# Gram blocks of a DLRM tower in three float32r passes, with x2 and the diagonal split into high and low parts

## The diff under test

- A Gram block becomes three float32r passes, high x high, low x high and high x low. ScalarE copies `x2t` into a high part `x2h` and the fields `x0t` into `x0h`, VectorE subtracts to get `x2l` and `x0l`, and ScalarE builds two diagonals, `diagh` and `diagl`, in place of one. In the first chunk of a tile two of the Gram blocks sit two and one slots later.
- `prod` keeps only the first of ScalarE's four groups; the other three go in turn to two places of `later`. ScalarE waits for the fold that read a place before it writes it again.
- `w2` comes in 13 pieces, each behind a `pairs` load of chunks 3 and 4, and not as one load behind chunk 2. The MLP's weights come in 7 portions behind the `pairs` loads of chunk 5, and not together behind chunk 3.
- The last tile's result is made as one row (1 x 128) instead of a column (128 x 1) and stored so.

```diff
 def gram_at(c):
-    return (2, 5, 8, 11) if c == 0 else (7, 10, 13, 16)
+    return (2, 5, 10, 12) if c == 0 else (7, 10, 13, 16)
...
+W2_PARTS = 13
+W2_WITH = (3, 4)
+TOP_WITH = 5
+LATER = 2
+X0_HIGH_AT = 17
+X0_LOW_AT = 18
+X2_HIGH_AT = (16, 6)
+X2_LOW_AT = (18, 7)
...
-        prod = sb("prod", [P, 2, 2, GF * NA * P])
+        prod = sb("prod", [P, 2, 2, GF * P])
+        later = sb("later", [P, LATER, 2, GF * P])
         x2t = sb("x2t", [P, 2, UNITS, P])
-        diag = sb("diag", [P, 2, UNITS, FC, UB])
+        x2h = sb("x2h", [P, 2, UNITS, P], F32R)
+        x2l = sb("x2l", [P, 2, UNITS, P], F32R)
+        x0h = sb("x0h", [P, 4, UNITS, GATHERS], F32R)
+        x0l = sb("x0l", [P, 4, UNITS, GATHERS])
+        diagh = sb("diagh", [P, 2, UNITS, FC, UB], F32R)
+        diagl = sb("diagl", [P, 2, UNITS, FC, UB], F32R)
...
+        def later_at(q, a):
+            return ((NA - 1) * q + a - 1) % LATER
+
+        def folded(v):
+            return (NA + 1) * (v // (NA - 1)) + v % (NA - 1) + 1
...
+            def w2_part(v):
+                fs = slice(FIELDS // W2_PARTS * v, FIELDS // W2_PARTS * (v + 1))
+                sp.dma_start(w2[:, fs, :], t_w2[:, fs, :]).then_inc(s_w2, LAND)
...
                     sp.dma_start(pairs[:, i, :], pair_of(n, i)).then_inc(s_pair[i], LAND)
+                    if n in W2_WITH and PAIRS * (n - W2_WITH[0]) + i < W2_PARTS:
+                        w2_part(PAIRS * (n - W2_WITH[0]) + i)
+                    if n == TOP_WITH:
+                        top_part(i)
...
-                if n == 2:
-                    sp.dma_start(w2[:, :, :], t_w2).then_inc(s_w2, LAND)
...
-                        nc.gpsimd.tensor_tensor(part[:, :, 0:wide], part[:, :, 0:wide],
-                                                part[:, :, a * wide:(a + 1) * wide], ALU.add
+                        nc.gpsimd.tensor_tensor(part, part, later[:, later_at(q, a), :, :], ALU.add
                                                 ).then_inc(s_fold, 1)
...
             def gram_of(g, s):
-                pe.wait_ge(s_x2t, 2 * g + s // 2 + 1)
+                pe.wait_ge(s_x2h, 2 * g + s // 2 + 1)
+                pe.wait_ge(s_x2l, 2 * g + s // 2 + 1)
                 if s == 0:
                     pe.wait_ge(s_diag, g + 1)
                 emptied("gram", g, s)
-                nc.tensor.matmul(ring("gram", g, s)[:, 0:FC * UB], x2t[:, g % 2, s, :],
-                                 diag[:, g % 2, s, :, :].rearrange("p f b -> p (f b)"),
-                                 start=True, stop=True).then_inc(s_gram_ps, 1)
+                for m, (x, d) in enumerate(((x2h, diagh), (x2l, diagh), (x2h, diagl))):
+                    mm = nc.tensor.matmul(ring("gram", g, s)[:, 0:FC * UB], x[:, g % 2, s, :],
+                                          d[:, g % 2, s, :, :].rearrange("p f b -> p (f b)"),
+                                          start=(m == 0), stop=(m == 2))
+                mm.then_inc(s_gram_ps, 1)
...
-                last_layer(t)
+                pe.wait_ge(s_h2, t)
+                for n in range(HID2 // P):
+                    mm = nc.tensor.matmul(ps_mlp[0:1, 0:P], top3[:, n:n + 1], h2[:, n, :],
+                                          start=(n == 0), stop=(n == HID2 // P - 1))
+                mm.then_inc(s_y_ps, 1)
...
+                a = ON_ACT.index(k)
+                if a > 0 and (NA - 1) * q + a - 1 >= LATER:
+                    act.wait_ge(s_fold, folded((NA - 1) * q + a - 1 - LATER))
+                to = later[:, later_at(q, a), :, :] if a else prod[:, q % 2, :, :]
...
+            def take_x0h(n):
+                act.wait_ge(*x0t_there(n))
+                wait(act, s_x0l, n)
+                nc.scalar.copy(x0h[:, :, :, :], x0t[:, n % 3, :, :, :]).then_inc(s_x0h, 1)
+
+            def take_x2h(g, h):
+                act.wait_ge(s_x2t, 2 * g + h + 1)
+                if h == 0:
+                    wait(act, s_gram_ps, UNITS * (g - 1))
+                nc.scalar.copy(x2h[:, g % 2, 2 * h:2 * h + 2, :], x2t[:, g % 2, 2 * h:2 * h + 2, :]
+                               ).then_inc(s_x2h, 1)
...
                 for b in (2 * part, 2 * part + 1):
-                    ins = nc.scalar.mul(diag[:, g % 2, :, :, b].rearrange("p s (j k) -> p j s k", j=4),
-                                        x0t[:, g % 3, :, :, :], mask[:, b:b + 1])
+                    for to, src in ((diagh, x0t[:, g % 3, :, :, :]), (diagl, x0l[:, :, :, :])):
+                        ins = nc.scalar.mul(
+                            to[:, g % 2, :, :, b].rearrange("p s (j k) -> p j s k", j=4),
+                            src, mask[:, b:b + 1])
...
-            for s in range(UNITS):
-                take_gram(ALL - 1, s)
+            take_gram(ALL - 1, 0)
+            take_gram(ALL - 1, 1)
+            take_x2h(ALL - 1, 1)
+            take_gram(ALL - 1, 2)
+            take_gram(ALL - 1, 3)
...
+            def take_x0l(n):
+                dve.wait_ge(s_x0h, n + 1)
+                wait(dve, s_diag, n)
+                nc.vector.tensor_tensor(x0l[:, :, :, :], x0t[:, n % 3, :, :, :],
+                                        x0h[:, :, :, :].bitcast(F32), ALU.subtract
+                                        ).then_inc(s_x0l, 1)
+
+            def take_x2l(g, h):
+                dve.wait_ge(s_x2h, 2 * g + h + 1)
+                place_of = slice(2 * h, 2 * h + 2)
+                nc.vector.tensor_tensor(x2l[:, g % 2, place_of, :], x2t[:, g % 2, place_of, :],
+                                        x2h[:, g % 2, place_of, :].bitcast(F32), ALU.subtract
+                                        ).then_inc(s_x2l, 1)
```

More of the change, by code:

```diff
@@ L181, in build @@
         y = sb("y", [P, 1])
+        y_row = sb("y_row", [1, P])
         ps_ring = [bank(f"ps_ring{i}") for i in range(RING)]
@@ L220, in build @@
         s_x2t = sem("s_x2t")
+        s_x2h = sem("s_x2h")
+        s_x2l = sem("s_x2l")
+        s_x0h = sem("s_x0h")
+        s_x0l = sem("s_x0l")
         s_diag = sem("s_diag")
@@ L278, in _, with top_part @@
         def _(sp):
+            def w2_part(v):
+                fs = slice(FIELDS // W2_PARTS * v, FIELDS // W2_PARTS * (v + 1))
+                sp.dma_start(w2[:, fs, :], t_w2[:, fs, :]).then_inc(s_w2, LAND)
+            def top_part(v):
+                if v == 0:
+                    sp.wait_ge(s_zeros, 1)
+                if v < 3:
+                    pieces = ((top1[:, v, :], t_top1[P * v:P * v + P, :]),)
+                elif v < 5:
+                    k = slice(2 * (v - 3), 2 * (v - 3) + 2)
+                    pieces = ((top2[:, k, :],
+                               t_top2.rearrange("(k p) n -> p k n", p=P)[:, k, :]),)
+                elif v == 5:
+                    pieces = ((top1c[0:CTX, :], t_top1[3 * P:3 * P + CTX, :]), (top3[:, :], t_top3))
+                else:
+                    pieces = ((b1[:, :], t_b1), (b2[:, :], t_b2))
+                for dst, src in pieces:
+                    sp.dma_start(dst, src).then_inc(s_top, LAND)
             def load_rows(n, pairs_of):
@@ L304, in _ @@
             sp.dma_start(ws[:, :, :], t_wu).then_inc(s_w0, LAND)
-            sp.dma_start(prod[0:ROWS, 0, 0, 0:PAIRS * P],
+            sp.dma_start(later[0:ROWS, 0, :, :].rearrange("p a b -> p (a b)")[:, 0:PAIRS * P],
                          t_wl.rearrange("p i m -> p (i m)")).then_inc(s_w0, LAND)
@@ L345, in fold @@
                 part = prod[:, q % 2, :, :]
-                wide = GF * P
                 at = (NA + 1) * q
@@ L528, in _ @@
                         if t == 1 and SLOTS * c + u == L3_AT:
-                            pe.wait_ge(s_w2, LAND)
-                            pe.wait_ge(s_top, LAND * 6)
+                            pe.wait_ge(s_w2, LAND * W2_PARTS)
+                            pe.wait_ge(s_top, LAND * 9)
                         tail(t, SLOTS * c + u)
@@ L578, in products @@
                         n = f - GF * k
-                        at = GF * ON_ACT.index(k) + n
-                        ins = nc.scalar.mul(prod[:, q % 2, i, P * at:P * at + P],
+                        ins = nc.scalar.mul(to[:, i, P * n:P * n + P],
                                             ring("y", j, i)[:, P * n:P * n + P],
@@ L587, in spread_fields @@
                     act.wait_ge(*x0t_there(g))
+                    act.wait_ge(s_x0l, g + 1)
                     wait(act, s_gram_ps, UNITS * (g - 1))
                 for b in (2 * part, 2 * part + 1):
-                    ins = nc.scalar.mul(diag[:, g % 2, :, :, b].rearrange("p s (j k) -> p j s k", j=4),
-                                        x0t[:, g % 3, :, :, :], mask[:, b:b + 1])
+                    for to, src in ((diagh, x0t[:, g % 3, :, :, :]), (diagl, x0l[:, :, :, :])):
+                        ins = nc.scalar.mul(
+                            to[:, g % 2, :, :, b].rearrange("p s (j k) -> p j s k", j=4),
+                            src, mask[:, b:b + 1])
                 if part == len(DIAG_AT) - 1:
@@ L630, in tail @@
                     wait(act, s_out, LAND * (t - 1))
```

(29 more changed lines are left out.)

## The computation

```python
def cin(inputs, f0, f1, f2):                  # inputs: (1024, 39, 16), gathered rows of 39 tables
    x0 = xk = inputs
    outs = []
    for W in (f0, f1, f2):
        z = jnp.einsum('bfd,bgd->bfgd', x0, xk).reshape(b, f * g, d)
        cur = jnp.einsum('bpd,pm->bmd', z, W) # 128 rows each
        outs.append(cur)
        xk = cur
    return jnp.sum(jnp.concatenate(outs, axis=1), axis=-1)

z = cin(e, f0, f1, f2)
h = jnp.concatenate([z, dense_ctx], axis=1)
h = jnp.maximum(h @ W_top1 + b_top1, 0.0)     # 512
h = jnp.maximum(h @ W_top2 + b_top2, 0.0)     # 256
y = h @ W_top3                                # (1024, 1)
```

## Where the time went without the edit

| | |
|---|---|
| time, median of 3 runs | 1320.64 us (1319.94 to 1321.01) |
| time of the profiled execution | 1320.58 us |
| its span | 1318.8 us |
| TensorE matmul busy | 1267.8 us (96%) |
| TensorE weight load busy | 972.8 us (74%) |
| VectorE busy | 1034.0 us (78%) |
| ScalarE busy | 753.4 us (57%) |
| GpSimd busy | 990.5 us (75%) |
| chain that ended last | PE 85%, DVE 9%, issue 2%, others 4% |

### Its profile

The page is one execution under the profiler, slowest core; times in us unless marked ns, Lnnn a source line. Parts: engine busy times, 40 slices in busy tenths (PEclk is TensorE's granted clock), DMA queues, the critical chain, the costliest instruction groups (busy, mean ns, idle before and its releaser), DMA issues.

```text
span 1318.8 us, 19719 instructions
## 1 busy us (share of the span) xinstructions
PE 1267.8 (96%) x5616; PEld 972.8 (74%) x5616; DVE 1034.0 (78%) x3248; ACT 753.4 (57%) x2572; POOL 990.5 (75%) x708
## 2 busy tenths in 40 slices
PE   2988999999999999999999999999999999999996
PEld 2666777777777777887778777787777777777785
DVE  3789898678886888778886788867888688877781
ACT  1554666566655666456665566655665566655672
POOL 7889888678885888768886788876888678754562
PEclk9999999999999999999999999999999999999999
DMA  5543222123222422224222242212322133221000
GB/s 180 128 139 91 63 65 68 47 51 67 63 62 51 57 62 63 56 55 63 64 60 55 48 63 68 64 46 56 63 64 61 56 46 70 62 57 45 1 1 1
DMA packets 180448, 81.90 MB, mean 62 GB/s; under 512 B 139642, under 2 KB 149242, under 8 KB 180212
## 3 DMA queue, kind: packets, MB, share of 16 engines
q1 hardware_dynamic: 101742, 70.80, 21.3%
q10 hardware_dynamic: 68358, 7.29, 3.9%
q0 software_dynamic: 10240, 2.58, 2.4%
HBM read 74.12 MB, written 6.49 MB: 61 GB/s over the span
## 4 chain that ended last, share of the span: by engine, by line
PE 85%; DVE 9%; issue 2%; POOL 1%; DMA 1%; ACT 1%; ACTq 1%; SPq 0%; POOLq 0%; DVEq 0%
PE ps_ring L412 57%; PE ps_l L388 14%; DVE acc L721 7%; PE ps_mlp L432 5%; PE ps_ring L421 4%; PE ps_mlp L448 2%; PE ps_mlp L457 1%; POOL emb L332 1%; DVE x1l L693 1%; PE ps_mlp L497 1%; DVE sum_next L698 1%; ACT prod L580 1%; DMA emb<-in_table,rows_of 0%; PE ps_mlp L514 0%; ACTq L545 0%
## 5 line engine op out<-in xcount | busy, mean ns | idle before, releaser
L721 DVE SCALAR_TENSOR_TENSOR acc<-ps_ring,x0t,acc 128x128 f32<-128x128 f32 x2816 | 769.6, 343 | 184.1 <-PE ps_ring L412 184.1
L580 ACT ACTIVATE prod<-ps_ring,x0t 128x128 f32<-128x128 f32 x2048 | 556.1, 383 | 473.0 <-PE ps_ring L412 472.7
L353 POOL TENSOR_TENSOR prod<-prod 128x1024 f32<-128x1024 f32 x192 | 460.2, 2397 | 223.7 <-ACT prod L580 221.8
L412 PE MATMUL ps_ring<-wh,x1h 128*128 128x512 f32 (+1 forms) x1280 | 598.0, 467 | 15.8 <-DVE acc L721 9.7
L412 PE MATMUL ps_ring<-wl,x1h 128*128 128x512 f32 (+1 forms) x1280 | 499.6, 390 | 0.0
L412 PE MATMUL ps_ring<-wh,x1l 128*128 128x512 f32 (+1 forms) x1280 | 498.4, 389 | 0.0
L332 POOL DMA_INDIRECT emb<-in_table,rows_of x320 | 330.6, 1033 | 66.6 <-issue 38.6
L412 PEld LDWEIGHTS ps_ring<-wh,x1h 128*128 128x128 f32 x1280 | 241.7, 189 | 106.7 <-issue 37.4
L412 PEld LDWEIGHTS ps_ring<-wl,x1h 128*128 128x128 f32 x1280 | 242.1, 189 | 76.8 <-issue 34.2
L412 PEld LDWEIGHTS ps_ring<-wh,x1l 128*128 128x128 f32 x1280 | 241.1, 188 | 52.1
L388 PE MATMUL ps_l<-pairs,ws 117*128 117x512 f32 x448 | 228.5, 593 | 0.0
(11 more groups left out here) (42 smaller groups left out, 314.5 us busy)
## 6 DMA issues: line engine op xcount, KB each, us to landing
pairs<-x_dram SPq DMA_DIRECT2D x221, 234.0 KB
same<-x_dram SPq DMA_DIRECT2D x32, 234.0 KB
emb<-in_table,rows_of POOLq DMA_INDIRECT x320
xt_dram<-spread ACTq DMA_DIRECT2D x32, 80.0 KB
x0t<-xt_dram SPq DMA_DIRECT2D x32, 80.0 KB, 3.1
gram<-in_w SPq DMA_DIRECT2D x3, 832.0 KB, 7.7
w<-in_w SPq DMA_DIRECT2D x1, 2496.0 KB, 11.0
x_dram<-emb ACTq DMA_DIRECT2D x32, 72.0 KB, 2.7
```

The source lines that it names most:

```text
L353: nc.gpsimd.tensor_tensor(part[:, :, 0:wide], part[:, :, 0:wide], part[:, :, a * wide:(a + 1) * wide], ALU.add).then_inc(s_fold, 1)
L412: mm = nc.tensor.matmul(out, x[:, g % 2, P * s:P * s + P], w[:, cols], start=(m == 0), stop=(m == 2))
L580: ins = nc.scalar.mul(prod[:, q % 2, i, P * at:P * at + P], ring("y", j, i)[:, P * n:P * n + P], x0t[:, g % 3, f % 4, 2 * h + i, f // 4:f ...
L721: nc.vector.scalar_tensor_tensor(to, src, x0, to, ALU.mult, ALU.add).then_inc(s_acc, 1)
```

## Timing with the edit

Change in run time: +1.8%.

The changed kernel takes 1343.88 us (1343.47 to 1344.7) where the one before takes 1320.3 us (medians of four executions each): a ratio of 1.0181, interval 1.0165 to 1.0197. It is 1.8% slower. The span of the profiled execution went from 1318.8 to 1342.9 us.

A forecast was written before the change was run, and what follows sets the result against it. The prediction took TensorE, busy 96% of the span, to set the time in the steady part, with VectorE's drains leading at third and fourth chunk ends. Terms -7.7 - 5 + 3 + 0.6 = -9 us gave 1311.5 us, range 1302 to 1318.

The forecast's parts named there:

- A Gram block gets 0.10 us shorter, from 0.54 to 0.44 us: TensorE's Gram blocks: three 320-column passes of about 0.146 us take 0.44 us, 0.10 us less per block than 0.54.
- Where VectorE leads, at the end of the third and fourth chunks, the later blocks gain nothing; the sum is 1.1 us a tile: Four blocks count in a tile's first two chunks, two in the others: 1.1 us less a tile, 7.7 for seven.
- VectorE's two new subtractions take about 0.6 us at a chunk's end and cost 0.05 us: Third and fourth chunks' ends: about 0.6 us of subtractions, estimated from 0.69 us for 512 columns, gives back some 0.05.
- ScalarE gets 5 us more work a chunk and falls behind by less than the ring covers: Mostly the second diagonal in slots 3 to 8: about 5 us more per chunk, under two slots behind, covered by the ring.
- Loading the weights w2 in pieces removes a standstill of 5 us: Kernel start: w2's load holds ScalarE's stores 4.12 us, TensorE idles 4.54 us; pieces remove it, about 5 us less.
- The first tile costs 3 us through VectorE's new work: First tile, with no tail and VectorE leading: new work of about 1 us a chunk costs 3 us.
- The end costs 0.6 us, the row store is nothing: Kernel end: x2's split before the last blocks adds about 0.6 us; the row store counts as nothing.
- The slower case that the prediction named: Every chunk: diagonals and subtractions free banks late, TensorE waits 0.5 us more in each of 28; 1325 us; chance of slower 0.09.

## Review

### Why the prediction was wrong

The forecast was 9 us faster; the kernel came out 23.6 us slower (1343.88 for 1320.3). A tile is four chunks, and a chunk is 20 slots, numbered 0 to 19; in each slot TensorE fills two of its ring of six PSUM banks, which VectorE or ScalarE then drains.

**Main cause.** VectorE's two new subtractions, `x0l` and the first `x2l` of a chunk, stand in slot 18, right ahead of the drains of slot 19. There GpSimd is adding up its products, and a VectorE instruction that reads two operands from SBUF doesn't get on while a GpSimd add runs: at the end of a third chunk they took 1.40 and 0.99 us, where alone they take 0.33 and 0.42. So slot 19's first bank comes free late, and TensorE stands still before slot 2 of the next chunk; slot 1 to slot 2 got 1.79 us longer at the start of a tile's first and fourth chunk and 0.98 us at that of the third. Four kernels show it. With the same full subtractions moved to slot 12 and slot 0 the kernel took 1309.26 us and a tile 156.2 us (161.1 with them in slot 18). With the subtractions left alone and GpSimd's three wide adds cut to a quarter, x0l fell from 1347 to 458 ns in the mean, a tile to 156.3 us and the kernel to 1297.62 us. With the subtractions cut to 8 columns in place the kernel took 1320.58 us and x0l still 1194 ns, since it goes on waiting for the add. And with ScalarE's second diagonal left out, 76 of its 109 us of new work, it stayed at 1344.8 us; the kernel with the subtractions moved has all of that work and is the fast one. So ScalarE's new work is not the cause. The held subtractions cost 4.9 us a tile (161.1 less 156.2), some 34 us for seven; the shorter Gram blocks give back 1.2 us a tile, 8.6 us. That leaves some 25 us for chunks 4 to 31, and 25.2 us were measured.

Point by point:

- *A Gram block gets 0.10 us shorter, from 0.54 to 0.44 us.* Right. The chain of waits of the changed kernel has three passes of one block in 0.44 us:

```profile
821.22 0.44 PE ps_ring L461 x3
```

- *Where VectorE leads, at the end of the third and fourth chunks, the later blocks gain nothing; the sum is 1.1 us a tile.* The size is right. In the kernel with the subtractions moved a tile takes 156.2 us for 157.46 before, 1.2 us less. The place was in part missed: VectorE's stall came at the end of the second chunk too, 0.98 us.

- *VectorE's two new subtractions take about 0.6 us at a chunk's end and cost 0.05 us.* This is the step that failed. They took 2.3 us together there, most of it waiting for GpSimd's adds, a wait the prediction had put at nothing. The prediction took its price from the subtraction `x1l`, 0.69 us for 512 columns. That one reads one of its operands from PSUM and is never held (685 ns without a GpSimd add beside it, 686 with one). The group to price it by was the pair multiplication, which like the new ones reads both operands from SBUF. In the page before it stands at 929 ns in the mean:

```profile
L687 DVE TENSOR_TENSOR pairs<-pairs,same 117x512 f32<-117x512 f32 x224 | 207.6, 929 | 13.6 <-DMA pairs<-x_dram 13.6
```

  In that trace it takes 682 ns where no add runs beside it and 1043 ns where one does. The waiting was in the profile before the change was made. By the prediction's own step VectorE could take some 0.55 us more there before TensorE has to wait; with the 2.3 us that were measured in place of 0.6 the same step gives 1.75, close to the stall of 1.79. On this the Trainium skill's page "GPSIMD Engine Reference", section 1, Specifications, has that GpSimd shares its SBUF interfaces with VectorE, with contention for VectorE instructions in a 2-port mode or with two SBUF inputs. The trace agrees: instructions with two SBUF inputs are held, those with one input in PSUM are not (the `acc` drains take 343 ns with an add beside them and 341 without).

- *ScalarE gets 5 us more work a chunk and falls behind by less than the ring covers.* Right in what it costs: leaving out its second diagonal changed nothing (1344.8 us). The work is less than forecast, 3.4 us a chunk (109 us in 32).

- *Loading the weights w2 in pieces removes a standstill of 5 us.* At most a small part came. The long hold of ScalarE's stores is gone, but TensorE's standstill of 4.54 us up to 77 us is still 3.55 us at the same place, there is a new one of 3.19 us, and chunks 0 and 1 got only 0.7 and 0.8 us shorter. Now ScalarE waits for GpSimd's adds before it writes one of the two places that hold its later products, and TensorE waits for ScalarE (the changed kernel's timeline, lines of ScalarE and TensorE):

```profile
76.00 0.77 PE L450 MATMUL ps_ring<-wh,x1h 128*128 128x512 f32 x1 [3.55 <-ACT later L628]
...
97.56 1.66 ACT L628 ACTIVATE later<-ps_ring,x0t 128x128 f32<-128x128 f32 x6 [3.64 <-POOL prod L392]
...
98.75 0.44 PE L450 MATMUL ps_ring<-wh,x1h 128*128 128x384 f32 x1 [3.19 <-ACT later L628]
```

  With three places in place of two these waits for an add are gone, the two standstills are 1.71 and 1.87 us long, and the two chunks take 3.0 us less in the trace, which is no more than such chunks vary from profile to profile; that kernel's time, 1340.43 us, is not clear of the changed kernel's. The forecast hadn't counted this wait at all. How much w2's pieces alone bring wasn't tried.

- *The first tile costs 3 us through VectorE's new work.* Together with the w2 term the forecast for the first four chunks was 2 us less; they took 4.4 us more (160.0 for 155.6), 4.2 of them in chunk 2 and 1.7 in chunk 3, the second with the same stall as in all later tiles. With the subtractions moved, these two took 36.5 and 35.8 us, 36.0 each before: away from slot 18 VectorE's new work costs there next to nothing. Up to 2.9 of chunk 2's 4.2 us may be chance: with only the last store changed it took 37.3 us in place of 40.2. In the longer one TensorE stood still for 2.50 us and its granted clock was then 0.5 for 3.4 us.

- *The end costs 0.6 us, the row store is nothing.* Wrong by its sign: the end got 5.2 us shorter. x2's split did add about 1 us (the last `x2t` was done at 1323.08 and the block began at 1324.08; before, 1293.72 and 1293.77). But from the store's issue to the end of the span it is 1.5 us with a row and was 7.6 us with a column, and with the column put back alone the changed kernel took 1350.93 us, 6.1 us more than the kernel without ScalarE's second diagonal (1344.8) on the same chip.

The slower case that the prediction named, ScalarE's diagonals and VectorE's subtractions making banks come free late, 1325 us, is what happened in its VectorE half; it gave a stall of 0.5 us in every chunk, where three of four chunks got 0.98 to 1.79.

The kernel with the subtractions moved took 1309.26 us, close to the 1311.5 that was forecast for the kernel as it was. That is luck in part: the tiles gained what was forecast, but the first four chunks took 2.0 us more than before where 2 us less was forecast, and the end 2.2 us less where 0.6 us more was.

### What to carry to other kernels

Before a VectorE instruction with two SBUF operands is added to a kernel in which GpSimd also works, look in the profile for one of the same kind of operands, and compare its mean with its shortest: the difference is what it waits for GpSimd, and a smaller tile doesn't shorten that. Put such an instruction in a slot where VectorE has idle time or GpSimd is only issuing, and not ahead of the drain that a ring of banks waits for; the same work cost 4.9 us a tile in slot 18 and nothing that can be seen in slots 12 and 0. A last result of a few hundred bytes is worth turning into one row before it is stored, as nothing hides its landing.

### What the runs showed of the hardware

- A VectorE instruction with two SBUF operands that begins beside a GpSimd add waits for the add's end and then does its work: it ended 24, 182, 282 and 551 ns behind the add for 8, 160, 256 and 512 columns, with 0.6 to 1.2 us of the add left on average when it began. That is 0.13 to 0.15 us less than it takes alone (175, 328, 416 and 683 ns), and close to 1 ns a column. The 8-column x2l, which began with 0.14 us of the add left, ended 101 ns behind it.
- It goes the other way too. In the kernel with the short adds, fifteen 128x256 adds began 13 to 38 ns after a pair multiplication that x0l and x2l followed without a gap. They took 1.82 us instead of 0.73, and the three VectorE instructions 0.68, 0.32 and 0.42 us, as they do alone: VectorE was ahead, and GpSimd was held until all three were through.
- A store of 128 x 4 bytes from 128 partitions landed 7.1 us after its issue (1311.22 to 1318.35 in the kernel before); the same 512 bytes from one partition let the span end 1.5 us after the issue. The Trainium skill's page "DMA: Bandwidth & Descriptors", section Rules for kernel authors, has that, for a load from a flat DRAM region, the shape of the SBUF tile decides how many descriptors a transfer is made of, more and smaller ones for 128 partitions than for one. For this store the traces agree: behind the column's issue they hold 144 packets of 4 bytes, behind the row's one of 512 bytes and one of 4. The column's packets were over by 1312.27 us, 6.1 us before the landing. That the one-partition shape is the faster here is this case's own number.
- TensorE's granted clock fell to half, from 2.4 to 1.2 GHz, around standstills. In the kernel before, TensorE stood still for 4.54 and 3.09 us up to 76.98 and 117.93 us, and the clock was 0.5 from 76.9 to 80.3 and from 117.8 to 121.2 us. With the subtractions moved it stood for 3.00 us up to 1284.69, and the clock was 0.5 from 1283.4 to 1290.2 us. After 1.66 us of standstill near the end it stayed at 1.0 in the changed kernel and was 0.5 for 3.4 us in the kernel with the column.
